# The last-rows stage of a two-layer graph network: source blocks of 512 nodes, a narrow last block, and LayerNorm means taken by the turning matmuls

**Profiler page.** The page is one execution under the profiler, slowest core; times in us unless marked ns, Lnnn a source line. Parts: engine busy times, 40 slices in busy tenths (PEclk is TensorE's granted clock), DMA queues, the critical chain, the costliest instruction groups (busy, mean ns, idle before and its releaser), DMA issues. The chain is left out here.

```text
span 4578.1 us, 63095 instructions
## 1 busy us (share of the span) xinstructions
PE 3134.4 (68%) x15935; PEld 1892.7 (41%) x15935; DVE 3045.5 (67%) x5251; ACT 1529.5 (33%) x3225; POOL 3174.7 (69%) x3201
## 2 busy tenths in 40 slices
PE   4577777777777777777555555556467877667797
PEld 3344544544554545444344443434333323222233
DVE  6776776776767777677455555555467877657677
ACT  3432332322322323222432221212245545435443
POOL 0477777777777777777177777777577777777453
PEclk7888888888878888888777777877679999879898
DMA  2332332333333333333322222222245655445564
GB/s 55 123 99 86 94 99 85 96 95 87 99 91 94 94 89 100 93 92 94 109 73 71 75 71 66 75 71 73 86 116 157 178 159 155 127 110 158 137 187 127
DMA packets 327612, 474.50 MB, mean 104 GB/s; under 512 B 78109, under 2 KB 187422, under 8 KB 327247
## 3 DMA queue, kind: packets, MB, share of 16 engines
q1 hardware_dynamic: 223998, 366.95, 24.3%
q0 software_dynamic: 100352, 102.96, 12.0%
q10 hardware_dynamic: 2896, 0.59, 0.1%
HBM read 266.31 MB, written 203.92 MB: 103 GB/s over the span
## 5 line engine op out<-in xcount | busy, mean ns | idle before, releaser
L856 POOL DMA_INDIRECT frows<-messages,fidx x2352 | 2301.6, 979 | 831.9 <-issue 669.3
L937 PE MATMUL fps_b<-hot_key,hot_lo 128*128 128x343 f32 x3136 | 1260.2, 509 | 423.9 <-PEq L70 418.8
L998 DVE TENSOR_TENSOR strip<-strip,fps_b 128x343 f32 x1568 | 788.8, 503 | 567.5 <-DVEq L70 523.9
L871 ACT ACTIVATE turned<-fps_t 128x512 f32<-128x512 f32 (+1 forms) x754 | 431.6, 572 | 1782.2 <-ACTq L70 1776.9
L927 PE MATMUL fps_sum<-hot,frows 128*64 128x80 f32 x4704 | 553.1, 302 | 561.4 <-PEq L70 561.4
L1198 POOL DMA_INDIRECT lrows<-messages,lidx x784 | 743.5, 948 | 273.0 <-issue 221.6
L937 PEld LDWEIGHTS fps_b<-hot_key,hot_lo 128*128 128x128 f32 x3136 | 549.1, 209 | 755.1 <-issue 709.3
L927 PEld LDWEIGHTS fps_sum<-hot,frows 128*64 128x64 f32 x4704 | 524.6, 196 | 656.1 <-issue 656.1
L966 DVE TENSOR_SCALAR hot_key<-iota_f,edge 128x343 f32<-128x343 f32 x1574 | 752.8, 478 | 0.1
L921 PE MATMUL fps_t<-ident,strip 128*128 128x128 f32 x2842 | 478.1, 293 | 51.3 <-PEq L70 51.2
L1370 ACT ACTIVATE pos<-l_c,coeff 128x896 f32<-128x896 f32 (+1 forms) x350 | 346.4, 990 | 438.3 <-PE l_c L1241 437.1
(11 more groups left out here) (210 smaller groups left out, 1911.4 us busy)
## 6 DMA issues: line engine op xcount, KB each, us to landing
adj<-turned SPq DMA_DIRECT2D x696, 256.0 KB
edge<-adj SPq DMA_DIRECT2D x249, 448.0 KB
adj_x<-adj SPq DMA_DIRECT2D x87, 448.0 KB
frows<-messages,fidx POOLq DMA_INDIRECT x2352, 2.4
messages<-msg SPq DMA_DIRECT2D x14, 1120.0 KB, 4.6
lrows<-messages,lidx POOLq DMA_INDIRECT x784
adj<-turned SPq DMA_DIRECT2D x58, 64.0 KB
edge<-adj SPq DMA_DIRECT2D x14, 224.0 KB
```

The costliest lines, as they stand in the source:

```text
L856: pool.indirect_dma_start(rows[:, q, k, :], None, tab_l[l].ap(), bass.IndirectOffsetOnAxis(ap=idx[:, q, k:k + 1], axis=0)).then_inc(s_got[ ...
L871: act.activation(turned[j][:, 0:(b - a) * P], ps_t[j][:, 0:(b - a) * P], ACT.Copy).then_inc(s_t_free, 1)
L937: pe.matmul(ps_b[n % KB][:, 0:NT * TWIN], hot_lo[:, s % 2, k, :], hot_key[:, n % KB, :], start=True, stop=True).then_inc(s_b, 1)
L998: dve.tensor_tensor(part, part, ps_b[n % KB][:, 0:NT * TWIN].rearrange("p (h w) -> p h w", w=TWIN), ALU.add).then_inc(v, 1)
```

**Timings so far.**

- time, median of 3 runs: 4577.13 us (4573.08 to 4579.15)
- the profiled execution, span: 4578.1 us
- busy in the span: TensorE (PE), VectorE (DVE), ScalarE (ACT), GpSimd (POOL): 68%, 67%, 33%, 69%
- 3400 to 3550 us: PE, DVE, POOL busy: 118.89, 118.95, 113.51 of 150 us
- 4300 to 4400 us: PE, DVE, POOL busy: 89.68, 67.83, 43.15 of 100 us
- cosine blends on DVE with the step's product on DVE (within the rows): 259 of 1155 ns

**Computes.**

```python
def _layernorm(x, axis=-1, eps=1e-05):
    m = jnp.mean(x, axis=axis, keepdims=True)
    v = jnp.var(x, axis=axis, keepdims=True)
    return (x - m) / jnp.sqrt(v + eps)

# layer 1: h is the output of the first LayerNorm
Wh = h @ W + b
row, col = (edge_index[0], edge_index[1])
Wr, Wc = Wh[row], Wh[col]
sim = jnp.sum(Wr * Wc, axis=-1) / jnp.maximum(nr * nc, EPS)
base = adj_v * sc * (row != col)
prop_pos = jax.ops.segment_sum((base * jax.nn.relu(sim))[:, None] * Wc, row, num_segments=n_nodes)
prop_neg = jax.ops.segment_sum((base * -jax.nn.relu(-sim))[:, None] * Wc, row, num_segments=n_nodes)
L1 = scale * (coeff[0] * prop_pos + coeff[1] * prop_neg + coeff[2] * Wh)

x = _layernorm(x + L0)      # first LayerNorm
x = _layernorm(x + L1)      # second LayerNorm, the output
```

**Modification.** The blocks become 11 of 512 nodes, one of 384 and one of 256 (a step has up to 2 x 512 columns); the chunks of nodes and the pairs of tiles are cut anew to fit. The steps of the narrow last block are spread between the last steps of the others: one final step of a block, then two narrow ones, and so on. The outputs come in 13 pieces, one for each block. The matrix of the turning matmuls is no longer the identity but I - 1/64 (times the gain, for the output), so that the turned sums come out with their mean over the features taken off; the mean of the residual is taken off ahead, in two new steps of a chunk's chain ("rest" for the second LayerNorm, "pre" for the next chunk's first one).

```diff
--- before.py
+++ after.py
...
-SB = 448
-NSB = NPAD // SB
-PAIRS = -(-NT // 2)
...
             OWN = 5
-            BOUNDS = (0, 7, 14, 21, 28, 32, 35, 39, 42, 46, 49)
+            BW = 4 * P
+            BOUNDS = (0, 8, 16, 24, 28, 32, 36, 40, 44, 47, 49)
+            BLOCK = [(4 * b, 4 * b + 4) for b in range(11)] + [(44, 47), (47, 49)]
+            PAIR = [(2 * p, 2) for p in range(23)] + [(46, 1), (47, 2)]
+            NSB = len(BLOCK)
             NC = len(BOUNDS) - 1
             SIZE = [hi - lo for lo, hi in zip(BOUNDS, BOUNDS[1:])]
-            BLOCKS = [P * hi // SB for hi in BOUNDS[1:]]
-            READY = [hi // 2 for hi in BOUNDS[1:-1]] + [PAIRS]
+            BLOCKS = [sum(last <= hi for first, last in BLOCK) for hi in BOUNDS[1:]]
+            READY = [sum(tile + m <= hi for tile, m in PAIR) for hi in BOUNDS[1:]]
...
-            for c in range(NC):
+            for c in range(NC - 1):
                 first_of.append(len(units))
                 for b in range(BLOCKS[c]):
-                    if BLOCKS[c] % 2 and c < NC - 2 and b < BLOCKS[c - 1]:
+                    if c == 1 and b < BLOCKS[0]:
                         continue
                     ps = range(upto[b], READY[c])
                     upto[b] = READY[c]
-                    visits.append((b, len(units), len(units) + len(ps) - 1))
+                    visits.append((b, range(len(units), len(units) + len(ps))))
                     units += [(b, p) for p in ps]
             first_of.append(len(units))
-            first_visit = len(visits) - NSB
-            visit_of = {u: k for k, (b, lo, hi) in enumerate(visits) for u in range(lo, hi + 1)}
-            again = {}
-            for k, (b, lo, hi) in enumerate(visits):
-                again[k] = [j for j in range(k) if visits[j][0] == b]
-
-            STEPS = ["back", "ln", "std", "ln2", "xt0", "xk0", "xt1", "xk1", "wh", "skip", "nrm", "unit", "ut0", "uk0", "ut1", "uk1"]
+            first_visit = len(visits)
+            at_end = []
+            for b in range(NSB - 1):
+                visits.append((b, range(len(units), len(units) + 1)))
+                units.append((b, len(PAIR) - 1))
+                for p in (2 * b, 2 * b + 1):
+                    at_end.append(len(units))
+                    units.append((NSB - 1, p))
+            at_end.append(len(units))
+            units.append((NSB - 1, len(PAIR) - 1))
+            visits.append((NSB - 1, at_end))
+            first_of.append(len(units))
+            visit_of = {u: k for k, (b, us) in enumerate(visits) for u in us}
+            again = {k: [j for j in range(k) if visits[j][0] == b] for k, (b, us) in enumerate(visits)}
+
+            STEPS = ["back", "ln", "std", "ln2", "xt0", "xk0", "xt1", "xk1", "wh", "skip", "nrm", "unit", "ut0", "uk0", "ut1", "uk1", "rest", "pre"]
             needs = [max(0, -(-P * BOUNDS[c + 1] // SLOPE_ROW) + 1 - first_row) if c < NC - 1 else n_rows for c in range(NC)]

-            plan, shared = [], {}
+            plan = []
             chain = [(c, step) for c in range(NC) for step in STEPS if SIZE[c] > 4 or step not in ("xt1", "xk1", "ut1", "uk1")]
-            chunks_done = [sum(1 for k in range(n) if k + 1 == len(chain) or chain[k + 1][0] > chain[k][0]) for n in range(len(chain) + 1)]
+            last_kept = [max(n for n, (d, step) in enumerate(chain) if d == c and step in ("uk0", "uk1")) for c in range(NC)]
+            chunks_done = [sum(last < n for last in last_kept) for n in range(len(chain) + 1)]
...
-            final = {visits[first_visit + 2 * c + 1][2] + LAG + 1: c for c in range(NCH)}
...
                 if event[0] == "unit" and event[1] in final:
-                    c = final[event[1]]
-                    plan += [("out", c, "turn"), ("out", c, "ln")]
-                    waiting = [[("out", c, "std")], [("out", c, "ln2"), ("out", c, "store")]]
+                    b = final[event[1]]
+                    plan += [("out", b, "turn"), ("out", b, "ln")]
+                    waiting = [[("out", b, "std")], [("out", b, "ln2"), ("out", b, "store")]]
...
-                ready = [both[:, q * CH * F:(q + 1) * CH * F].rearrange("p (c f) -> p c f", f=F) for q in range(2)]
+                ready = [both[:, q * 4 * F:(q + 1) * 4 * F].rearrange("p (c f) -> p c f", f=F) for q in range(2)]
...
                 def bank(k):
+                    if k == len(visits) - 1:
+                        return ps_iota
                     return ps_sum if k >= free_from and (k - free_from) % 2 == 1 else ps_o

                 def rest_of(b):
-                    return rest_t[:, b % 8 * SB:(b % 8 + 1) * SB]
+                    return rest_t[:, b % NREST * BW:b % NREST * BW + width(b)]

...
-                        for h in range(halves(p)):
-                            last = pe.matmul(ps_c[u % 2][:, h, 0:SB], unit_t[h * F:(h + 1) * F, (2 * p + h) * P:(2 * p + h + 1) * P], unit_t[h * F:(h + 1) * F, b * SB:(b + 1) * SB], start=True, stop=True)
+                        for h in range(m):
+                            last = pe.matmul(ps_c[u % 2][:, h, 0:width(b)], unit_t[h * F:(h + 1) * F, (tile + h) * P:(tile + h + 1) * P],
+                                             unit_t[h * F:(h + 1) * F, nodes(b)], start=True, stop=True)
...
-                                    last = pe.transpose(ps_h[:, j * F:(j + 1) * F], feat[:, at:at + P], ident[0:F, 0:F])
+                                    last = pe.matmul(ps_h[:, j * F:(j + 1) * F], feat[:, at:at + P], centre[0:F, :], start=True, stop=True)
...
                         elif event[0] == "out" and event[2] == "turn":
-                            c = event[1]
-                            emptied(pe, first_visit + 2 * c + 1)
+                            b = event[1]
+                            emptied(pe, first_visit + b)
                             pe.wait_ge(s_o_free, first_visit)
                             pe.wait_ge(s_uk, HB[NC])
-                            if c:
-                                pe.wait_ge(s_ovar, c)
-                            for j in range(CH):
-                                pe.matmul(ps_h[:, j * F:(j + 1) * F], out_t[:, (c * CH + j) * P:(c * CH + j + 1) * P], eye2[:, :], start=True, stop=False)
-                                at = c % 4 * CH * P + j * P
-                                last = pe.matmul(ps_h[:, j * F:(j + 1) * F], rest_t[:, at:at + P], eye2[:, :], start=False, stop=True)
-                            last.then_inc(s_oback, 1)
+                            if b:
+                                pe.wait_ge(s_oadd, b)
+                            first, last = BLOCK[b]
+                            for j in range(last - first):
+                                if b < NSB - 1:
+                                    pe.matmul(ps_h[:, j * F:(j + 1) * F], out_t[:, (first + j) * P:(first + j + 1) * P], centre_g[:, :], start=True, stop=False)
+                                turned = pe.matmul(ps_h[:, j * F:(j + 1) * F], rest_of(b)[:, j * P:(j + 1) * P], centre_g[:, :], start=(b == NSB - 1), stop=True)
+                            turned.then_inc(s_oback, 1)
...
-                    def centre(i, m, s_done):
-                        a, b = t1[:, 0:m, :], t2[:, 0:m, :]
-                        link(dve.tensor_reduce(mom[:, 0, i], a, AX.X, ALU.add))
+                    def centred(i, m):
+
+                        link(dve.tensor_reduce(mom[:, 0, i], x_sb[:, i, :], AX.X, ALU.add))
                         link(dve.tensor_scalar(mom[:, 0, i], mom[:, 0, i], 1.0 / F, None, ALU.mult))
-                        link(dve.tensor_tensor(a, a, spread(mom[:, 0, i], m), ALU.subtract))
-                        link(dve.tensor_tensor(b, a, a, ALU.mult))
-                        link(dve.tensor_reduce(mom[:, 1, i], b, AX.X, ALU.add))
+                        link(dve.tensor_tensor(x_sb[:, i, :], x_sb[:, i, :], spread(mom[:, 0, i], m), ALU.subtract))
+
+                    def variance(i, m, s_done):
+                        link(dve.tensor_tensor(t2[:, 0:m, :], t1[:, 0:m, :], t1[:, 0:m, :], ALU.mult))
+                        link(dve.tensor_reduce(mom[:, 1, i], t2[:, 0:m, :], AX.X, ALU.add))
                         dve.tensor_scalar(mom[:, 1, i], mom[:, 1, i], 1.0 / F, EPS_LN, ALU.mult, ALU.add).then_inc(s_done, 1)
+
+                    def residual(c):
+                        i, m = part(c), SIZE[c]
+                        link(dve.tensor_tensor(x_sb[:, i, :], x_sb[:, i, :], skip[:, i, :], ALU.add))
+                        centred(i, m)

                     def layer(c):
                         i, m = part(c), SIZE[c]
                         dve.wait_ge(s_back, c + 1)
-                        link(dve.tensor_tensor(t1[:, 0:m, :], turned(m), skip[:, i, :], ALU.add))
-                        link(dve.tensor_tensor(t1[:, 0:m, :], t1[:, 0:m, :], x_sb[:, i, :], ALU.add))
-                        centre(i, m, s_var)
+                        link(dve.tensor_tensor(t1[:, 0:m, :], turned(m), x_sb[:, i, :], ALU.add))
```

(52 more changed lines are left out.)

**Forecast.** GpSimd was taken to bound the row gathering and TensorE the part behind the last row. Terms of -35 (steps), -5 (last block), -8 (final LayerNorm) and +8 (buffer waits) gave -40 us: 4537 us, range 4505 to 4570.

**After the run.** Faster: a run takes 0.82% less time than it did.

The changed kernel takes 4538.9 us (median of 4 runs, 4535.52 to 4540.95), the kernel before 4575.1 us beside it: a ratio of 0.9918, 95% interval 0.9903 to 0.9933, or 36 us less. The two profiled spans are 4538.2 and 4578.1 us.

What follows compares the result with a forecast made beforehand.

Steps and rivals of the forecast that it cites:

- The place: Behind the last row: TensorE, busy 89.68 of 100 us, takes step after step and sets the pace.
- The count: Behind the rows: 91 steps with 75,300 columns become about 81 with 58,500, for 35 us less.
- The tail after the last copy: From the last block's copy to the end: block shrinks from 448 to 256 nodes, saving about 5 of 18.5 us.
- the 8 us allowed for the rows: Dense rows: steps about 14% wider make GpSimd wait for a buffer, 8 us more.
- TensorE's price per column: Behind the rows: TensorE's time goes by columns, 1.85 us per 896, making 35 us less.
- The output's LayerNorm: Final LayerNorm: loses subtractions, a reduction and the 1.56 us addition, but comes 13 times instead of 7; about 8 us less.
- The order of the narrow steps: Between the final steps: narrow steps make VectorE the limit, priced at nothing beyond the 8 us of the final LayerNorm.
- the premise that four buffers absorb such work: While rows are gathered: GpSimd sets the pace, so work added or saved elsewhere costs or gives nothing while four row buffers absorb it.

**Why the time was forecast well and its terms were not.**

**The main cause.** The kernel became 36 us faster (4575.1 to 4538.9 us; 38.9 us inside the function by the traces) because the stretch in which blocks become final shrank from 137.1 to 86.5 us. The larger part of that comes from the new cut: with the narrow block's steps put behind the others and the means given back to VectorE, that stretch still took only 105.5 us, 31.6 less than before, and the kernel ran at 0.9949 of the time before (0.9930 to 0.9968). That kernel keeps the new blocks, chunks and pairs, one output for each block, and the residual sums moved ahead into the chain; these sums are some 2.4 us of the 31.6, by an estimate from the trace before. The final part now has 12 steps on blocks of up to 512 nodes and 25 on one of 256, in place of 51 steps on blocks of 448. The means in the turning matmuls and the order of the narrow steps share the other 19 us of that stretch.

**What was right.** The place: most of the gain came behind the last row, where TensorE was said to take step after step. The count: 91 steps behind the last row were to become about 81 with 58,500 columns, and 80 with 56,960 came. The tail after the last copy was to lose 5 us and lost 6.6. The predicted 4537 us is 2 us from the measured time, and that is in part luck: a wrong unit gave nearly the right sum, the 8 us allowed for the rows came from another cause, and 4.7 us that the forecast had not priced were made up for by a larger gain at the end.

**The step that failed: TensorE's price per column.** The forecast took 1.85 us for 896 columns and charged 16,700 columns fewer at that rate, 35 us. But a step with one tile takes TensorE as long as one with two in the same block. The trace of the kernel before shows it: cosines of a two-tile step, a one-tile step and a two-tile step start 1.86 and 1.85 us apart.

```profile
4416.79 1.02 PE L1241 MATMUL l_c<-unit_t 64*128 64x448 f32 x4
...
4418.65 1.02 PE L1241 MATMUL l_c<-unit_t 64*128 64x448 f32 x2
...
4420.50 1.02 PE L1241 MATMUL l_c<-unit_t 64*128 64x448 f32 x4
```

When TensorE was made to compute a dummy second half in the one-tile steps of the changed kernel, nothing moved: 5.18 us for a pair of steps with and without it. The two halves of a step read partitions 0 to 63 and 64 to 127 for the cosines, and write separate halves of the partitions for the products, and run side by side. The Trainium skill, TensorEngine Tiling (Array Packing), section Tiling Modes, says so in general: different tiles of the array, each tied to its own partitions, can run their matmuls in parallel; the trace agrees, with 1.06 us for one or two halves of 512 columns. So the right unit is width times steps: 91 x 448 = 40,768 before, and 43 steps with 18,944 plus 37 with 12,416 after, 31,360 in all. At 1.855 us for 448 that is 39 us less, near the 35 of the forecast, but in other places: between the last row and the copy of the first final block the width rises by 1,024, about 4 us, and that stage took 5.7 us more where the columns had promised 7 us less; in the final part it falls by 10,432, about 43 us. Width is not quite the whole price either: with the order and the means undone, steps on the 256-node block came 1.22 us apart where TensorE was busy without a break at the higher clock, 0.16 us more than their width makes at that rate. At 1.22 us for each of the 25, the 43 us become about 39.

**The step that was mis-sized: LayerNorm and the order.** The output's LayerNorm was to give 8 us, with the moved addition and the six extra pieces in that sum. With the means taken by VectorE again, all else kept, the final stretch took 105.3 us instead of 86.5, so the turning matmuls save 18.8 us there, but they cost 7.2 us in the rows (below); net, the function was 11.8 us longer without them. The order of the narrow steps, counted as nothing, is worth 7.2 us, together with the moment at which an output is finished: with these steps put behind the others, the final stretch took 5.8 us and the tail 1.0 us more. The two depend on each other: with the means on VectorE, the order made no difference to that stretch (105.3 and 105.5 us). VectorE's 8.8 us of added work (77.17 to 85.96 us busy) is less than half of the 18.8; at the same time TensorE's busy time rose by 15 us for the same 460 matmul records, at a granted clock of 0.84 instead of 1.00. VectorE's idle time accounts for the other 10.0 us: about 6.0 are more gaps between the short instructions of the LayerNorm, each of which needs the one before it, 2.4 are waits for the turned sums and 1.6 waits for ScalarE. So VectorE's own chain is nearly 15 of the 18.8 us; what TensorE's lower clock adds shows in the last 4 at most.

**The step with a wrong cause: the rows.** The forecast allowed 8 us there, for wider steps. The rows did take 7.9 us more, 960.6 instead of 952.7 us, but not for that: with both the order and the means undone, and the wide steps kept, they took 952.8 us, and with the means alone undone 953.4 us. The cost is that of taking the mean off on VectorE, now twice for each chunk inside the chain instead of once there and once behind the rows. VectorE also frees the row buffers, in its program's order, and GpSimd's waits for one rose from 5.5 to 15.7 us between 3400 and 3700 us, the longest from 0.3 to 5.7 us; with the means alone undone they were 8.0 us, with both undone 6.6. So the premise that four buffers absorb such work did not hold there. Another 4.7 us went ahead of the first row and had not been priced; 57.9 to 58.2 us stand there in all five kernels with the new first chunk of eight tiles, and whether the longer chunk or the work set ahead of it costs them was not tried.

**How sure.** The intervals of whole times overlap between the changed kernel and each single undoing, so the shares above rest on stage times of one execution each; the kernel with the dummy half repeats the changed kernel's within 0.4 us, and the time of the rows is the same within 0.6 us in the two kernels that have the means on VectorE. The narrower last block and the single final step of each other block were not tried apart: by the copies' starts, 24.1 of the 31.6 us fall ahead of the last block's own run.

**What to carry to other kernels.**

Before charging matmuls by columns, see whether two of them occupy different halves of the array: start-to-start distances in the timeline tell, and a half-filled pair cost as much as a full one here. Cut a static schedule so that the work behind the last input has few and narrow steps; here that was worth more than making the steps themselves cheaper. Moving an operation off the tail puts it somewhere else: this change gave 7 of 19 us back in the rows, where the row buffers did not hide the work added to VectorE.

**Seen of the hardware, not expected.**

TensorE's granted clock in the final stretch was a mean of 0.88 before, 1.00 in the changed kernel, and 0.89, 0.84 and 0.76 in the three with a part undone; it moves between its two levels, 1.2 and 2.4 GHz. In the kernel before, TensorE waits 2.23 us for VectorE ahead of 4437.16, and its turning matmuls still take 0.39 us a pair at 4442.69. After a second wait, of 2.33 us, the same cosines take 1.86 us instead of 1.02, and the same turning matmuls 0.63 us a pair at 4458.08:

```profile
4437.16 1.02 PE L1241 MATMUL l_c<-unit_t 64*128 64x448 f32 x4 [2.23 <-DVE con_x L1416]
...
4442.69 0.39 PE L1333 MATMUL l_h<-eye,sums_t 128*128 128x64 f32 x2
...
4450.22 1.86 PE L1241 MATMUL l_c<-unit_t 64*128 64x448 f32 x4 [2.33 <-DVE con_x L1416]
...
4458.08 0.63 PE L1333 MATMUL l_h<-eye,sums_t 128*128 128x64 f32 x2
```

So work taken off VectorE, or narrow steps put between, also kept TensorE at the higher level. How much of the whole gain that is was not measured by itself; with both undone, the stretch was 31.6 us shorter than before at an even lower mean clock.

A multiplication of 256 elements on VectorE with both operands in SBUF took 0.43 or 2.26 us in the changed kernel, the latter while GpSimd ran a product:

```profile
4463.25 2.73 POOL L1211 TENSOR_TENSOR acc<-acc,edge 128x1024 f32<-128x1024 f32 x1 [3.80 <-DVE acc L1448]
...
4464.00 2.26 DVE L1529 TENSOR_TENSOR both<-t,mom 128x256 f32<-128x256 f32 x1
...
4471.39 0.43 DVE L1529 TENSOR_TENSOR both<-t,mom 128x256 f32<-128x256 f32 x1
```

The long one ends (4466.26) just after GpSimd's product does (4465.98). The Trainium skill, SBUF — State Buffer, sections Who interferes with whom and Summary: rules for kernel authors, says that a VectorE instruction with two SBUF inputs contends with a GpSimd instruction that reads SBUF, and that the one that comes second waits for the whole of the other; the trace agrees in this instance.
